# Two slots instead of three for the gathered rows of a graph network's second layer, given back tile by tile, and two groups set aside between the counted ones

## The chip, the cores and the metric

The kernel runs on one core of one Trainium2 chip. The metric is device time in microseconds (us) from start to end of one execution, all in one launch; less is better.

## The reference, cut to what matters

```python
N, E, D, R = 6250, 200000, 256, 8     # nodes, edges, features, edge types
# dst is sorted: dst = N * u**2, so low nodes have many edges and high ones few
h  = relu(layernorm(x))
agg = segment_sum(h[src], dst)
x  = x + relu(((1 + eps) * h + agg) @ W1 + b1) @ W2 + b2              # layer 1
h  = relu(layernorm(x))
msg = (h @ weight[r] for each type r)[edge_type, src]                 # layer 2
x  = x + segment_sum(msg, dst) * 0.5**0.5 + bias + (h @ loop_weight) * 0.5**0.5
```

## The kernel before, in words

The 200,000 sorted edges are cut into tiles of 128 and groups of 8 tiles (196 groups; the last, number 195, has 3 tiles). A group's edges can be summed in one of two ways.

**Gathering.** GpSimd (POOL) issues one indirect DMA for each tile (`gather`, L828, issue at L836), which fetches the 128 source rows of 256 floats from DRAM into a slot of the tile `rows`. There are three slots of 8 tiles (`SLOTS`, L117). TensorE (PE) multiplies the rows by a one-hot matrix that ScalarE (ACT) has made, and so adds them up by destination node (layer 1: L1855, layer 2: L1934). In layer 2 the one-hot tells 8 types and 16 nodes apart, and the sums come in bins of 8, 4, 2 or 1 tiles (`BIN_REGIONS`, L315): for each bin PE does all tiles of the first half of the features, then of the second half, and raises the semaphore `s_bin`. VectorE (DVE) adds each bin to a ring of sums (L1608).

**Counting.** For the first groups, whose nodes have many edges, PE builds a matrix of how often each source node points to each destination (L1792 in layer 1; L1784 in layer 2, four matmuls a tile, from a key tile made by DVE at L1381 and added up by DVE at L1417), and multiplies it densely with all of h (L1808, L1821, 49 matmuls for one "super" of bins). Counted groups need no gather. In layer 2 these are groups 0 to 24 (`HG1`, L184); 25 to 195 are gathered, 171 in all.

**Order.** Layer 2 is written as rounds of 8 steps, one gathered group to a round (`scatter_typed`, L1925; the loop at L1978). A planner with fixed costs (`hot_tables`, L36) decides ahead how many tiles are counted and how many dense matmuls are done in each step; counting and dense work end by round 107. The gathered groups go in the order 26, 27, ..., 195, and then group 25, which is "set aside" (`ASIDE1`, `order1`, L190): its nodes belong to the first 128, which are held in a sum of their own. Once the last edge of a block of 128 nodes has been added, the block is finished at the end of that round (`final`, L1953): PE multiplies by the loop weight (L1962, 4 matmuls) and the 8 type weights (L1974, 32 matmuls), DVE adds the rest, SP stores. There are 49 such finals, three to ten rounds apart at first, one in two rounds late. The last three are of block 47 after round 169, of block 48 after round 170, and of block 0 in round 171.

**Slots.** Before the first tile of a group POOL waits until the group that had the slot is done: in layer 2 for the last bin of the group three before (L832). PE waits at the start of a group until all its tiles have landed (L1931); in the last group it waits tile by tile. PE's and DVE's programs are in fixed order, so a wait holds everything behind it on that engine. POOL has nothing else to do in layer 2 than these gathers.

```python
                b = seq % SLOTS
                former = seq - SLOTS
                if 0 <= former < NR:
                    pool.wait_ge(s_group, former + 1)
                elif former >= NR:
                    pool.wait_ge(s_bin, first_bin[former - NR + 1])
```

Of the kernel before, what the change touches and what calls it, by code (L numbers as in the profile page):

```python
# [100 lines left out]
def gnn_program(nc, x, src, dst, edge_type, W1, b1, W2, b2, eps, Wrel, rel_bias, Wloop, out):  # L101
# [81 lines left out]
    B1, W1N = 4, 16  # L183
    HG1 = 25  # L184
    HT1 = HG1 * KT
    KEYS1 = R * NA * B1
    KB = KEYS1 // 4
    NE1 = 2
    NR1 = NG - HG1
    order1 = list(range(HG1 + ASIDE1, NG)) + list(range(HG1, HG1 + ASIDE1))  # L190
    REGIONS1 = ((0, 56, 8), (56, 112, 4), (112, HT1, 2))
    bins1, supers1 = hot_layout(N, E, REGIONS1, W1N, B1)
    NBIN1, NSUP1 = len(bins1), len(supers1)
    starts1 = [bins1[a][0] for a, _ in supers1]
# [4 lines left out]
    assert node_at(HT1) + W1N + 8 < P and DENSE == NA  # L199

# [76 lines left out]
    def staged_by(s):  # L277

        return dense_done(s - 1) // DENSE

    def turned_by(s):

        return staged_by(s - 1)

# [3 lines left out]

    assert all(dense1_by[min(dense1_at[i] + 4, len(dense1_by) - 1)] <= (i + 1) * DENSE for i in range(NSUP1))
    assert all(dense_by[min(dense_at[i] + 4, NSLOT - 1)] <= (i + 2) * DENSE for i in range(NSUP))  # L290
# [10 lines left out]
    def ring_needs(g, tiles):  # L301
# [28 lines left out]
    def final_ready(j):  # L330

        for r in range(1, NR1 - ASIDE1):
            if node_at((HG1 + ASIDE1 + r) * KT) - DRIFT >= P * (j + 1):
                return r
        return NR1 - ASIDE1

# [35 lines left out]
    def group_of(seq):  # L372
        return order0[seq] if seq < NR else order1[seq - NR]

    def rows_count(seq):

        return 16 * sum(tiles_of(group_of(n)) for n in range(seq % SLOTS, seq + 1, SLOTS) if n != NR - 1)

# [8 lines left out]
    with ExitStack() as ctx:  # L387
# [32 lines left out]
        zero1 = sb("zero1", [P, 1])  # L420
        check = sb("check", [P, 2, 20])
        bound = sb("bound", [P, 2, 20])
        broken = check
# [79 lines left out]
        homes += [(more[:], 3), (tiles_at(keys[:, 0:3 * D], 3), 3), (tiles_at(lows[:, HT1:HT1 + 2 * D], 2), 2),  # L503
                  (tiles_at(local[:].rearrange("p g k -> p (g k)")[:, 0:3 * D], 3), 3),
# [4 lines left out]
        home_start = [sum(n for _, n in homes[:k]) for k in range(len(homes))]  # L509
        assert len(h1_at) == NT and HT1 + 2 * D <= HT and 3 * D <= min(HT, NR * KT)  # L510

# [299 lines left out]
        def _(pool):  # L811
# [69 lines left out]
        def _(act):  # L881
# [55 lines left out]
            def make_nodes(m):  # L937

                if m >= 1:
                    act.wait_ge(s_noded, m)  # L940
                low = NN * m if NN * m < HT else NN * m - HT
# [167 lines left out]
        def _(dve):  # L1109
# [11 lines left out]
            for n, most in ((0, W - 1), (1, W - 1), (2, W - 1), (3, WD - WB), (4, WB - 1), (5, DRIFT),  # L1121
                            (6, WS - 1), (7, WS - 1), (8, WS - 1), (9, B1 - 1), (10, W1N - B1), (11, P - W1N),
                            (12, P * (JOINT + 1) - 1), (13, P - 1), (14, P - WS)) + tuple(
                                (16 + n, w - 1) for n, (_, _, w) in enumerate(WIDTHS[:-1])):
                nc.vector.memset(bound[:, 0, n:n + 1], float(most))
# [138 lines left out]
            def hot_spans(row, op):  # L1264
                nc.vector.tensor_reduce(check[0:1, row, 10:11], offs1_f, axis=AX.X, op=op)
                nc.vector.tensor_reduce(check[0:1, row, 11:12], starts1_f, axis=AX.X, op=op)
                nc.vector.tensor_reduce(check[0:1, row, 3:4], offs_f, axis=AX.X, op=op)
# [5 lines left out]
            def drifts():  # L1273

                for i, (a, _) in enumerate(supers):
                    nc.vector.memset(drift[:, i:i + 1], -node_at(bin_start[a]))
                for n, g in ((12, HG + ASIDE), (13, HG1 + ASIDE1), (14, HG1 + ASIDE1 - 1), (15, HG)):
                    for row in range(2 if n == 15 else 1):
                        nc.vector.tensor_copy(check[0:1, row, n:n + 1], base_i[:, g:g + 1])
# [16 lines left out]
            def deferred(k):  # L1296
# [6 lines left out]
                if k == 3:  # L1303
                    dve.wait_ge(s_spans, 2)
                    nc.vector.scalar_tensor_tensor(out=flat_typed[:, 0:HT1], in0=highs[:, 0:HT1], scalar=float(B1),
                                                   in1=flat_typed[:, 0:HT1], op0=ALU.mult, op1=ALU.add
                                                   ).then_inc(s_key1, 1)
                    dve.wait_ge(s_key1, 1)
# [8 lines left out]
                if k == 18:  # L1317
                    aside = bin_at[(HG1 + ASIDE1) * KT]
                    nc.vector.tensor_scalar(bins_i[:, aside:], bins_i[:, aside:], RING - 1, None, ALU.bitwise_and)
# [49 lines left out]
            def make(t):  # L1369
# [11 lines left out]
                nc.vector.tensor_scalar(e_key1[:, (t - HT) % NE1], iota_h[:], flat_typed[:, t - HT:t - HT + 1], None,  # L1381
                                        ALU.is_equal).then_inc(s_made, 1)
# [360 lines left out]
        def _(pe):  # L1743
# [168 lines left out]
            def scatter_typed(r, q):  # L1912

                seq = NR + r
                b = seq % SLOTS
                if q == 0:
# [159 lines left out]
```

## Time and profile before

| What | us |
|---|---|
| median of 3 runs | 2855.49 (2853.82 to 2856.26) |
| the profiled execution, its own time | 2850.51 |
| its span, first to last instruction | 2848.6 |
| PE / POOL / ACT / DVE busy in the span | 2439.7 / 2084.2 / 1443.9 / 1324.3 |
| of POOL: 2142 indirect DMAs of L836 | 2052.5 |

A busy time is the sum of the instructions' durations; matmuls are pipelined and overlap a little. "Idle before" names what ended an idle time: `<-issue` means that the engine waited for nothing that the profile shows. Layer 1 fills the first 1050 us or so, layer 2 the rest. Round and group r of layer 2 below are counted from 0 in the order of gathering.

### The profile page before, as it was taken

The numbers are of one execution on the slowest core, as the hardware profiler recorded it, in microseconds if no ns is written. First come the engines' busy times: TensorE is split into PE (matmuls) and PEld (weight loads), VectorE is DVE, ScalarE is ACT, GpSimd is POOL, SyncE is SP. The second block draws the span as 40 slices with busy tenths as digits, with TensorE's granted clock in tenths as the row PEclk, the third lists the DMA queues.
The fourth block names the chain that finished last, engine by engine and source line by source line (L and its number), as shares of the span: only waits on it lengthen the run. The fifth ranks groups of instructions, "written<-read, shape, count | busy, mean of one in ns | idle before, by whom it ended". The sixth has DMA issues, their size and how long they took to land.

```text
span 2848.6 us, 47957 instructions
## 1 busy us (share of the span) xinstructions
PE 2439.7 (86%) x15058; PEld 2182.9 (77%) x15058; DVE 1324.3 (46%) x3459; ACT 1443.9 (51%) x3300; POOL 2084.2 (73%) x2160
## 2 busy tenths in 40 slices
PE   2888999999999985778889788899889788788888
PEld 1788889988888884667778677788778777777777
DVE  7866666766676633332332534433431233333332
ACT  7766565555444324455454654554544444444443
POOL 4777777777777667777777777777767777777774
PEclk8578999999999987889999999999999889899999
DMA  8444444444444436333333333333333334343442
GB/s 249 126 120 119 117 125 124 128 127 123 130 129 124 120 105 207 117 104 106 108 106 108 112 108 113 111 109 113 104 98 107 117 114 120 114 117 116 121 117 77
DMA packets 162449, 342.47 MB, mean 120 GB/s; under 512 B 39627, under 2 KB 92809, under 8 KB 162194
## 3 DMA queue, kind: packets, MB, share of 16 engines
q0 software_dynamic: 102912, 280.90, 34.2%
q1 hardware_dynamic: 58604, 56.08, 6.2%
q10 hardware_dynamic: 678, 2.40, 0.3%
q8 instruction: 122, 2.00, 0.3%
q14 instruction: 133, 1.09, 0.1%
HBM read 311.95 MB, written 27.27 MB: 119 GB/s over the span
## 4 chain that ended last, share of the span: by engine, by line
POOL 39%; PE 34%; issue 15%; DVE 5%; ACT 4%; DMA 2%; DVEq 2%; SPq 0%; ACTq 0%
POOL rows L836 39%; PE psum L1934 8%; PE psum L1974 6%; PE psum L1808 5%; PE psum L1821 5%; PE psum L1855 4%; PE psum L1784 2%; PE psum L1792 1%; DMA rows<-h_rows,src_idx 1%; ACT big L1040 1%; PE psum L1962 1%; PE psum L1884 1%; DVE e_keys L1374 1%; DVE big L1608 1%; PE psum L1877 1%
## 5 line engine op out<-in xcount | busy, mean ns | idle before, releaser
L836 POOL DMA_INDIRECT rows<-h_rows,src_idx x2142 | 2052.5, 958 | 697.6 <-issue 639.1
L1934 PE MATMUL psum<-onehot,rows 128*128 128x128 f32 x5452 | 834.2, 300 | 259.5 <-DMA rows<-h_rows,src_idx 195.8
L1934 PEld LDWEIGHTS psum<-onehot,rows 128*128 128x128 f32 x5452 | 788.0, 212 | 335.4 <-DMA rows<-h_rows,src_idx 217.2
L994 ACT ACTIVATE onehot<-iota_p,typed 128x128 f32<-128x128 f32 x1368 | 417.9, 388 | 434.6 <-PE psum L1934 433.6
L1608 DVE TENSOR_TENSOR big<-big,psum 128x256 f32 x788 | 332.1, 421 | 603.9 <-PE psum L1934 478.3
L1855 PEld LDWEIGHTS psum<-onehot,rows 128*128 128x128 f32 x3116 | 492.4, 210 | 48.7 <-DMA rows<-h_rows,src_idx 16.6
L1855 PE MATMUL psum<-onehot,rows 128*128 128x80 f32 x3116 | 484.3, 285 | 16.0 <-DMA rows<-h_rows,src_idx 13.3
L1808 PE MATMUL psum<-big 128*128 128x256 f32 x1372 | 397.7, 390 | 4.2 <-DVE big L1400 4.2
L1974 PE MATMUL psum<-store,big 128*128 128x256 f32 x1568 | 346.4, 379 | 0.0
L949 ACT ACTIVATE e_node<-e_far,one 128x512 f16<-128x512 f16 x246 | 177.6, 722 | 318.9 <-PE psum L1792 196.6
L1974 PEld LDWEIGHTS psum<-store,big 128*128 128x128 f32 x1568 | 297.9, 190 | 40.6
L943 ACT ACTIVATE e_far<-iota_h,lows 128x128 f16<-128x128 f16 x984 | 312.8, 389 | 5.1 <-DVE keys L1188 1.5
L1400 DVE TENSOR_TENSOR big<-big,psum 128x490 f32 (+3 forms) x383 | 224.3, 586 | 176.3 <-PE psum L1792 117.8
L1792 PE MATMUL psum<-e_keys,e_node 128*128 128x490 f16 (+3 forms) x784 | 253.0, 356 | 45.3 <-DVE e_keys L1374 27.0
L1808 PEld LDWEIGHTS psum<-big 128*128 128x128 f32 x1372 | 255.1, 195 | 23.8 <-DVE big L1400 5.4
L1374 DVE TENSOR_SCALAR e_keys<-iota_h,keys 128x490 f16<-128x490 f16 (+3 forms) x784 | 240.4, 340 | 14.2 <-PE psum L1792 13.9
L1381 DVE TENSOR_SCALAR e_keys<-iota_h,typed 128x1568 f16<-128x1568 f16 x200 | 130.5, 653 | 176.8 <-PE psum L1784 175.5
L998 ACT ACTIVATE onehot<-onehot,one 128x1024 f32<-128x1024 f32 x171 | 196.3, 1148 | 5.6
L1784 PE MATMUL psum<-e_keys,e_node 128*128 128x392 f16 x800 | 185.2, 358 | 0.0
L1821 PE MATMUL psum<-big 128*128 128x256 f32 x576 | 159.7, 384 | 10.7 <-DVE big L1417 10.7
L1056 ACT COPY big<-zero 128x2048 f32<-128x2048 f32 x49 | 92.9, 1896 | 149.1 <-PE psum L1974 149.1
L1630 DVE SCALAR_TENSOR_TENSOR w<-psum,w 128x256 f32<-128x256 f32 x49 | 20.8, 425 | 311.8 <-PE psum L1974 311.8
(186 smaller groups left out, 1604.9 us busy)
## 6 DMA issues: line engine op xcount, KB each, us to landing
rows<-h_rows,src_idx POOLq DMA_INDIRECT x2142, 2.9
h_rows<-h SPq DMA_DIRECT2D x49, 128.0 KB
rest_rows<-x SPq DMA_DIRECT2D x49, 128.0 KB
w<-rest_rows SPq DMA_DIRECT2D x49, 128.0 KB, 2.9
rows<-in_x_dram SPq DMA_DIRECT2D x12, 512.0 KB, 9.3
h_rows<-big SPq DMA_DIRECT2D x12, 512.0 KB, 5.1
x_in<-in_x_dram SPq DMA_DIRECT2D x48, 128.0 KB
out_dram<-w SPq DMA_DIRECT2D x48, 128.0 KB
```

Source lines behind the costliest of these rows:

```text
L836: pool.indirect_dma_start(out=rows[:, b, k], out_offset=None, in_=table, in_offset=bass.IndirectOffsetOnAxis(ap=of[:, k:k + 1], axis=0),). ...
L943: last = nc.scalar.activation(e_far[:, k], iota_h[:, 0:P], ACT.Square, bias=lows[:, low + k:low + k + 1])
L994: last = nc.scalar.activation(onehot[:, seq % 2, k], iota_p[:], ACT.Square, bias=typed[:, order1[r], k:k + 1], scale=-1.0)
L1374: nc.vector.tensor_scalar(e_key[:, t % NE, 0:n], iota_h[:, 0:n], keys[:, t:t + 1], None, ALU.is_equal).then_inc(s_made, 1)
L1608: nc.vector.tensor_tensor(cols, cols, bank[bin_bank[n]][:, 0:C * P].rearrange("p (r w) -> p r w", r=C * R), ALU.add).then_inc(s_binned, 1)
L1784: mm = nc.tensor.matmul(bank[COUNT1[b]][:, 0:KB], e_node[:, t // NN % 2, t % NN], e_key1[:, (t - HT) % NE1, b * KB:(b + 1) * KB], start=t ...
L1792: nc.tensor.matmul(bank[COUNT[n % 2]][:, 0:cols], e_node[:, t // NN % 2, t % NN], e_key[:, t % NE, 0:cols], start=t == a, stop=t == z - 1) ...
L1808: mm = nc.tensor.matmul(bank[DENSED[i % 2]][:, 0:D], cnt[:, i % 2, a], h[:, a], start=a == 0, stop=a == NA - 1)
L1821: mm = nc.tensor.matmul(bank[DENSED1][:, 0:D], cnt1[:, a].rearrange("p r w -> p (r w)"), h1_at[a], start=a == 0, stop=a == NA - 1)
L1855: mm = nc.tensor.matmul(of[:, c * W:(c + 1) * W], rows[:, b, k, c * P:(c + 1) * P], onehot[:, seq % 2, k, 0:W], start=k == 0, stop=k == ti ...
L1934: mm = nc.tensor.matmul(of[:, c * P:(c + 1) * P], rows[:, b, k, c * P:(c + 1) * P], onehot[:, seq % 2, k], start=first_one, stop=last_one)
L1974: last = nc.tensor.matmul(bank[FRONT][:, 0:D], of, wrel[:, c, r], start=False, stop=c == C - 1 and r == R - 1)
```

## The change

Layer 2 uses two of the three slots (`rows` keeps its size). Layer 1 is as before. POOL no longer waits for the whole group that had the slot, but before each tile that opens a bin of that former group, for that bin. Groups 22 and 23 are set aside and gathered last, in place of group 25; 24 and 25 are counted instead. So 24 groups are counted in place of 25 (192 tiles for 200), and 172 are gathered in place of 171. The planner lays the counting out anew; the rounds 0 to 169 gather the same groups in the same order, with the same finals. Then come round 170 with group 22, its end with the final of block 48, round 171 with group 23, and the final of block 0 in round 172. The checks that DVE makes of the lists in layer 1 are split accordingly.

```diff
-    ASIDE, ASIDE1 = 2, 1
+    ASIDE, ASIDE1 = 2, 2
...
-    HG1 = 25
-    HT1 = HG1 * KT
+    LOW1, MORE1 = 22, 2
+    FIRST1 = LOW1 + ASIDE1 + MORE1
+    HT1 = (LOW1 + MORE1) * KT
...
-    NR1 = NG - HG1
-    order1 = list(range(HG1 + ASIDE1, NG)) + list(range(HG1, HG1 + ASIDE1))
-    REGIONS1 = ((0, 56, 8), (56, 112, 4), (112, HT1, 2))
+    NR1 = NG - LOW1 - MORE1
+    order1 = list(range(FIRST1, NG)) + list(range(LOW1, LOW1 + ASIDE1))
+    REGIONS1 = ((0, 56, 8), (56, 112, 4), (112, LOW1 * KT, 2), (FIRST1 * KT - MORE1 * KT, FIRST1 * KT, 2))
+
+    def counting(tile):
+
+        return tile if tile < LOW1 * KT else tile - ASIDE1 * KT
+
+    def counted_tile(n):
+        return n if n < LOW1 * KT else n + ASIDE1 * KT
...
-    BIN_REGIONS = ((HT1, 296, 8), (296, 392, 4), (392, 592, 4), (592, 784, 2), (784, 1128, 2),
+    BIN_REGIONS = ((LOW1 * KT, (LOW1 + ASIDE1) * KT, 8), (FIRST1 * KT, 296, 8), (296, 392, 4), (392, 592, 4), (592, 784, 2), (784, 1128, 2),
                    (1128, 1176, 1), (1176, NG * KT, 1))
...
+    def slot_of(seq):
+
+        return seq % SLOTS if seq < NR else (seq - NR) % 2
+
+    def former_in(seq):
+
+        return max((n for n in range(max(seq - SLOTS, 0), seq) if slot_of(n) == slot_of(seq)), default=None)
...
+    def bins_for(seq, k):
+
+        tile = order1[seq - NR] * KT + k
+        return next(n for n, (a, z) in enumerate(type_bins) if a <= tile < z) + 1
...
             def gather(seq, g, table, of):
-                b = seq % SLOTS
-                former = seq - SLOTS
-                if 0 <= former < NR:
+                b, former = slot_of(seq), former_in(seq)
+                if former is not None and former < NR:
                     pool.wait_ge(s_group, former + 1)
-                elif former >= NR:
-                    pool.wait_ge(s_bin, first_bin[former - NR + 1])
                 for k in range(tiles_of(g)):
+                    if former is not None and former >= NR and (
+                            k < tiles_of(group_of(former)) and (k == 0 or bins_for(former, k) != bins_for(former, k - 1))):
+                        pool.wait_ge(s_bin, bins_for(former, k))
                     pool.indirect_dma_start(
...
-                for a, z, step in ((0, HG1, NA * B1), (HG1, GB, WS)) if b == 0 else ((0, GB, WS),):
+                for a, z, step in ((0, LOW1, NA * B1), (LOW1, LOW1 + ASIDE1, WS), (LOW1 + ASIDE1, FIRST1, NA * B1),
+                                   (FIRST1, GB, WS)) if b == 0 else ((0, GB, WS),):
...
-                nc.vector.tensor_reduce(check[:, row, 9:10], flat_typed[:, 0:HT1], axis=AX.X, op=op)
-                nc.vector.tensor_reduce(check[:, row, 6:7], flat_typed[:, HT1:(NG - 1) * KT], axis=AX.X, op=op)
+                for n, a, z in ((9, 0, LOW1), (19, LOW1 + ASIDE1, FIRST1), (20, LOW1, LOW1 + ASIDE1), (6, FIRST1, NG - 1)):
+                    nc.vector.tensor_reduce(check[:, row, n:n + 1], flat_typed[:, a * KT:z * KT], axis=AX.X, op=op)
```

## Rows read from the trace of the kernel before

**Rows 1.** Busy time of each engine in stretches of layer 2 (x: instructions), granted clock

```profile
core 0: us, PE busy (x) PEld busy (x) DVE busy (x) ACT busy (x) POOL busy (x), PEclk, DMA share, GB/s
1072.80:1193.30 120.50, 80.72 (x505) 66.40 (x506) 41.50 (x71) 60.40 (x154) 92.75 (x92) 0.81 0.57 175
1193.30:1434.60 241.30, 194.54 (x1214) 167.88 (x1213) 78.28 (x154) 120.99 (x289) 183.76 (x189) 0.90 0.36 105
1434.60:1689.70 255.10, 220.76 (x1373) 193.94 (x1371) 89.09 (x184) 132.97 (x297) 194.09 (x200) 0.95 0.37 109
1891.40:2193.30 301.90, 268.90 (x1685) 240.72 (x1684) 106.38 (x229) 153.14 (x330) 214.95 (x225) 0.98 0.36 105
2193.30:2523.20 329.90, 267.45 (x1550) 243.31 (x1550) 103.88 (x246) 147.92 (x328) 249.50 (x265) 0.90 0.40 116
```

**Rows 2.** Waits of layer 2 from 1095 us on: total us, times, longest

```profile
POOL rows L836 <- issue: 402.1, 1320, 0.3
POOL rows L836 <- PE psum L1934: 26.7, 26, 5.5
...
PE psum L1934 <- DMA rows<-h_rows,src_idx: 176.6, 66, 5.5
PE psum L1934 <- DVE big L1608: 53.4, 37, 2.1
```

**Rows 3.** Waits in the stretches that start at 1072, 1891 and 2193 us

```profile
PE psum L1934 <- DMA rows<-h_rows,src_idx: 44.2, 10, 19.2
...
POOL rows L836 <- PE psum L1934: 20.8, 7, 5.5
...
PE psum L1934 <- DMA rows<-h_rows,src_idx: 55.5, 19, 5.0
```

**Rows 4.** The gathers of layer 2 (L836), one by one: duration in ns, landing

```profile
L836 POOL DMA_INDIRECT rows<-h_rows,src_idx x1363: 942/946/1886, 1072.8 to 2816.0; - x195
...
DMA to landing us min/median/max: 2.7/2.8/3.9
```

**Rows 5.** The gathered matmuls of layer 2 (L1934), one by one

```profile
L1934 PE MATMUL psum<-onehot,rows x5452: 272/275/583, 1087.5 to 2828.1; 128*128 128x128 f32 x195
```

**Rows 6.** Timeline of PE at the end of round 87 and in round 88: start, us

```profile
1990.61 7.07 PE L1974 MATMUL psum<-store,big 128*128 128x256 f32 x32
1997.52 0.61 PE L1934 MATMUL psum<-onehot,rows 128*128 128x128 f32 x4
...
1999.71 0.61 PE L1934 MATMUL psum<-onehot,rows 128*128 128x128 f32 x4
...
2006.91 1.50 PE L1934 MATMUL psum<-onehot,rows 128*128 128x128 f32 x12
```

**Rows 7.** Timeline of POOL: first and last tile of group 90, first of 91

```profile
1992.97 0.95 POOL L836 DMA_INDIRECT rows<-h_rows,src_idx  x1 [0.30 <-issue]
...
2001.73 0.95 POOL L836 DMA_INDIRECT rows<-h_rows,src_idx  x1 [0.30 <-issue]
2007.79 0.94 POOL L836 DMA_INDIRECT rows<-h_rows,src_idx  x1 [5.12 <-PE psum L1934]
```

**Rows 8.** Costs of one counted tile, from the groups of layer 2 by form

```profile
L1417 DVE TENSOR_TENSOR big<-big,psum 128x392 f32 x260 | 130.3, 570 | 44.1 <-PE psum L1784 37.8 <-issue 6.3
L1381 DVE TENSOR_SCALAR e_keys<-iota_h,typed 128x1568 f16<-128x1568 f16 x198 | 129.3, 653 | 176.8 <-PE psum L1784 175.5
```

**Rows 9.** Timeline, a counted tile's matmuls among gathered ones

```profile
1192.57 0.83 PE L1784 MATMUL psum<-e_keys,e_node 128*128 128x392 f16 x4
1193.07 1.03 PEld L1934 LDWEIGHTS psum<-onehot,rows 128*128 128x128 f32 x8
1193.23 1.05 PE L1934 MATMUL psum<-onehot,rows 128*128 128x128 f32 x8
```

**Rows 10.** Timeline of the end, rounds 169 to 171

```profile
2815.98 0.94 POOL L836 DMA_INDIRECT rows<-h_rows,src_idx  x1 [0.30 <-issue]
...
2817.47 7.07 PE L1974 MATMUL psum<-store,big 128*128 128x256 f32 x32
...
2824.60 3.74 PE L1934 MATMUL psum<-onehot,rows 128*128 128x128 f32 x32
...
2828.17 1.03 PE L1962 MATMUL psum<-store,bias_r 128*128 128x256 f32 x4
...
2836.79 1.13 PE L1962 MATMUL psum<-store,bias_r 128*128 128x256 f32 x4 [0.46 <-ACT bias_r L1049]
...
2837.75 7.07 PE L1974 MATMUL psum<-store,big 128*128 128x256 f32 x32
```

**Rows 11.** The checks of layer 1 on DVE

```profile
L1244 DVE TENSOR_REDUCE check<-typed 128x1 f32<-128x1360 f32 x2 | 3.1, 1555 | 0.0
L1243 DVE TENSOR_REDUCE check<-typed 128x1 f32<-128x200 f32 x2 | 0.7, 350 | 0.0
```

More of the change, by code:

```diff
@@ L188, in gnn_program @@
     NE1 = 2
-    NR1 = NG - HG1
-    order1 = list(range(HG1 + ASIDE1, NG)) + list(range(HG1, HG1 + ASIDE1))
-    REGIONS1 = ((0, 56, 8), (56, 112, 4), (112, HT1, 2))
+    NR1 = NG - LOW1 - MORE1
[5 more added lines that the diff above has]
+        return n if n < LOW1 * KT else n + ASIDE1 * KT
     bins1, supers1 = hot_layout(N, E, REGIONS1, W1N, B1)
+    bins1 = [(counting(a), counting(z - 1) + 1) for a, z in bins1]
     NBIN1, NSUP1 = len(bins1), len(supers1)
-    starts1 = [bins1[a][0] for a, _ in supers1]
     HOT1 = 105
@@ L198, in gnn_program @@
     assert HT1 <= QUARTER and HT1 <= HT and HT1 % NN == 0 and KEYS1 % 4 == 0 and KB <= 512 and R % 4 == 0
-    assert node_at(HT1) + W1N + 8 < P and DENSE == NA
+    assert node_at(FIRST1 * KT) + 8 < P and LOW1 * KT % NN == 0 and ASIDE1 * KT % NN == 0 and DENSE == NA
     all_bins = bins + [(HT + a, HT + z) for a, z in bins1]
@@ L281, in turned_by @@
     def turned_by(s):
-        return staged_by(s - 1)
+        return staged_by(s - 1 if s < LATE else s - 3)
     def supers_by(s):
         return turned_by(s - 1)
-    assert all(dense1_by[min(dense1_at[i] + 4, len(dense1_by) - 1)] <= (i + 1) * DENSE for i in range(NSUP1))
+    assert all(dense1_by[min(dense1_at[i] + 6, len(dense1_by) - 1)] <= (i + 1) * DENSE for i in range(NSUP1))
     assert all(dense_by[min(dense_at[i] + 4, NSLOT - 1)] <= (i + 2) * DENSE for i in range(NSUP))
@@ L332, in final_ready @@
         for r in range(1, NR1 - ASIDE1):
-            if node_at((HG1 + ASIDE1 + r) * KT) - DRIFT >= P * (j + 1):
+            if node_at((FIRST1 + r) * KT) - DRIFT >= P * (j + 1):
                 return r
@@ L373, in group_of @@
         return order0[seq] if seq < NR else order1[seq - NR]
+    def slot_of(seq):
+        return seq % SLOTS if seq < NR else (seq - NR) % 2
+    def former_in(seq):
+        return max((n for n in range(max(seq - SLOTS, 0), seq) if slot_of(n) == slot_of(seq)), default=None)
     def rows_count(seq):
-        return 16 * sum(tiles_of(group_of(n)) for n in range(seq % SLOTS, seq + 1, SLOTS) if n != NR - 1)
+        return 16 * sum(tiles_of(group_of(n)) for n in range(seq + 1) if slot_of(n) == slot_of(seq) and n != NR - 1)
+    def bins_for(seq, k):
+        tile = order1[seq - NR] * KT + k
+        return next(n for n, (a, z) in enumerate(type_bins) if a <= tile < z) + 1
     h0_rows = nc.dram_tensor("h0_rows", (NT * P, D), F32, kind="Internal").ap()
@@ L420, in gnn_program @@
         zero1 = sb("zero1", [P, 1])
-        check = sb("check", [P, 2, 20])
-        bound = sb("bound", [P, 2, 20])
+        check = sb("check", [P, 2, 21])
+        bound = sb("bound", [P, 2, 21])
         broken = check
@@ L502, in gnn_program @@
                       for t in range(0, n, 4)]
-        homes += [(more[:], 3), (tiles_at(keys[:, 0:3 * D], 3), 3), (tiles_at(lows[:, HT1:HT1 + 2 * D], 2), 2),
+        homes += [(more[:], 3), (tiles_at(keys[:, 0:3 * D], 3), 3), (tiles_at(lows[:, FIRST1 * KT:FIRST1 * KT + 2 * D], 2), 2),
                   (tiles_at(local[:].rearrange("p g k -> p (g k)")[:, 0:3 * D], 3), 3),
@@ L509, in gnn_program @@
         home_start = [sum(n for _, n in homes[:k]) for k in range(len(homes))]
-        assert len(h1_at) == NT and HT1 + 2 * D <= HT and 3 * D <= min(HT, NR * KT)
+        assert len(h1_at) == NT and FIRST1 * KT + 2 * D <= HT and 3 * D <= min(HT, NR * KT)
         slow_wrel = late(C * SQ, C * R * D).rearrange("p (c r d) -> p c r d", c=C, r=R)
@@ L940, in make_nodes @@
                     act.wait_ge(s_noded, m)
-                low = NN * m if NN * m < HT else NN * m - HT
+                low = NN * m if NN * m < HT else counted_tile(NN * m - HT)
                 for k in range(NN):
@@ L1265, in hot_spans @@
                 nc.vector.tensor_reduce(check[0:1, row, 10:11], offs1_f, axis=AX.X, op=op)
-                nc.vector.tensor_reduce(check[0:1, row, 11:12], starts1_f, axis=AX.X, op=op)
+                nc.vector.tensor_reduce(check[0:1, row, 11:12], starts1_f[:, 0:supers1[-1][0] + 1], axis=AX.X, op=op)
                 nc.vector.tensor_reduce(check[0:1, row, 3:4], offs_f, axis=AX.X, op=op)
@@ L1276, in drifts @@
                     nc.vector.memset(drift[:, i:i + 1], -node_at(bin_start[a]))
-                for n, g in ((12, HG + ASIDE), (13, HG1 + ASIDE1), (14, HG1 + ASIDE1 - 1), (15, HG)):
+                for n, g in ((12, HG + ASIDE), (13, LOW1 + ASIDE1), (14, LOW1 + ASIDE1 - 1), (15, HG)):
                     for row in range(2 if n == 15 else 1):
@@ L1304, in deferred @@
                     dve.wait_ge(s_spans, 2)
-                    nc.vector.scalar_tensor_tensor(out=flat_typed[:, 0:HT1], in0=highs[:, 0:HT1], scalar=float(B1),
-                                                   in1=flat_typed[:, 0:HT1], op0=ALU.mult, op1=ALU.add
-                                                   ).then_inc(s_key1, 1)
+                    for a, z in ((0, LOW1 * KT), ((LOW1 + ASIDE1) * KT, FIRST1 * KT)):
+                        last = nc.vector.scalar_tensor_tensor(out=flat_typed[:, a:z], in0=highs[:, a:z], scalar=float(B1),
+                                                              in1=flat_typed[:, a:z], op0=ALU.mult, op1=ALU.add)
+                    last.then_inc(s_key1, 1)
                     dve.wait_ge(s_key1, 1)
@@ L1317, in deferred @@
                 if k == 18:
-                    aside = bin_at[(HG1 + ASIDE1) * KT]
+                    aside = bin_at[FIRST1 * KT]
                     nc.vector.tensor_scalar(bins_i[:, aside:], bins_i[:, aside:], RING - 1, None, ALU.bitwise_and)
@@ L1380, in make @@
                 dve.wait_ge(s_count, max(HT, t - NE1 + 1))
-                nc.vector.tensor_scalar(e_key1[:, (t - HT) % NE1], iota_h[:], flat_typed[:, t - HT:t - HT + 1], None,
+                tile = counted_tile(t - HT)
+                nc.vector.tensor_scalar(e_key1[:, (t - HT) % NE1], iota_h[:], flat_typed[:, tile:tile + 1], None,
                                         ALU.is_equal).then_inc(s_made, 1)
@@ L1914, in scatter_typed @@
                 seq = NR + r
-                b = seq % SLOTS
+                b = slot_of(seq)
                 if q == 0:
```

2 lines of the change are left out of this document (1 added, 1 removed).

## The prediction, on record before the result was known

> **What bounds the kernel now.** I read the busy times by stretch first, then the waits, then single instructions, because the change touches layer 2 alone. In layer 2 the share of PE looks highest, but POOL is the engine that never rests: from 2193 to 2523 us it issues 265 indirect DMAs in 330 us [rows 1], 1.25 us each, and a gather lasts 0.95 us as a rule [rows 4] with 0.30 us of issue before it [rows 7]. POOL waited for PE only 26.7 us in all of the layer, 26 times; each holds the usual 0.30, so the true stalls are 26.7 - 7.8 = 18.9 us [rows 2], nearly all between 1891 and 2193 us [rows 3]. PE waited 176.6 us for rows [rows 2]. So POOL sets the pace, and a microsecond that POOL loses is lost at the end, unless PE is late there anyway. PE is late in one stretch, some rounds before 107 (PE 269 of 302 us busy at a clock share of 0.98) [rows 1]; and after the last gather, where 30 us of PE's work remain [rows 10].
>
> **Part 1, two slots given back by bins.** POOL may now issue a tile of group r only when PE has done the bin of group r-2 that holds the place. Before it was the whole of group r-3. Where does POOL run further ahead than that today? Group 90 shows it. POOL issued its first tile at 1992.97 us [rows 7], while PE was in the final after round 87 and began group 88 at 1997.52; the first bin of two tiles was done near 1999.0, as its eight matmuls start at 1997.52 and end before the third set at 1999.71 [rows 6]. With two slots that tile is 6.4 us too early. What queues behind it on POOL is every later gather; who waits for those is PE, at the start of group 90. On the other side, the wait of today before group 91, 5.12 us until PE had ended group 88 (twelve matmuls from 2006.91) [rows 6, 7], goes away in this form.
>
> For the sum I took such times of all 171 groups (1363 gathers from 1072.8 to 2816.0 us [rows 4]; 5452 matmuls from 1087.5 to 2828.1 us [rows 5]) and carried the delays forward by three rules: a gather starts 0.30 us after the one before it, or after the bin that frees its place; a group starts on PE when PE has done its earlier work (its measured length, waits for rows left out) and its last row has landed, 2.8 us after its issue [rows 4], so 1.85 after its end. With three slots given back whole these rules end at 2847.1 us with 19.4 us of POOL stalls, where the trace has 2848.6 and 18.9; so they describe this kernel. With two slots by bins, the stalls are 44.5 us: group 2 2.6, 11 1.1, 20 4.1, 28 1.3, 36 2.0, 37 3.0, 48 2.0, 63 1.7, 67 1.6, 79 1.0, 87 1.4, 90 4.0, 97 3.3, 99 1.1, 100 6.7, 103 4.3, 170 2.9, and 0.6 in three small ones. By stretch: 14.3 before group 48, where there was none; 27.4 in groups 48 to 107, in place of 19.4; 2.9 after. PE's own lateness shifts it by 13.7 us at round 47, 21.2 at round 107 and 22.3 at the end. **Term: +22.3.** Bounds: if two slots suffice, the 18.9 of today go, -18.9. The other end, each lead of today taken by itself with nothing carried forward: 38 groups, 103 us in sum, 9.3 the longest; most of them would be repaid by the one before, so that this is an outer bound and not a likely one. I take the carried value, because the same rules return the stalls of today.
>
> The added waits themselves: today's ride on the first gather of a group, and the gap ahead of it is the usual 0.30 us; the new ones ride in the same way, some 600 more. I cost them at nothing; the cover is that they are met before POOL comes to them.
>
> **Part 2, one more gathered group.** Eight gathers of 1.25 are 10.0 us on POOL. On PE it is 32 matmuls, 3.74 us [rows 10]. Which counts? Shifted by one group, POOL's last gather would end at 2816.9 + 10.0 = 2826.9 and land at 2828.8. PE reaches the new round 171 only after the final of block 48, which starts at 2828.17 and takes 1.03 + 7.07 less their overlap, until some 2836 [rows 10]. So 7 us of PE's work hide the group's gathers: that is what setting a group aside buys. **Term: +3.7**; 10.0 is the bound if the cover is gone.
>
> **Part 3, eight counted tiles fewer.** Four matmuls of a counted tile keep PE from 1192.57 to 1193.23, 0.66 us [rows 9]; eight are 5.3 us. DVE is spared 8 x 0.65 and four bins x 4 x 0.57, 14 us [rows 8], mostly beside other work. PE's relief only counts where PE is late; the stretch before round 107 is about half of that. **Term: -3**, bounds 0 and -10 (with DVE's evacuations that PE now and then waits for). The planner's new layout moves the same matmuls between rounds; I put it at 0, give or take 5.
>
> **Part 4, checks on DVE in layer 1.** Two passes that take 1.555 + 0.350 us become four over the same columns [rows 11]; with the split key step and lists, some eight short operations of 0.2 to 0.35, 2 us, at the start of layer 1. DVE is not its bound; 0, bound +2.
>
> **Sum.** 22.3 + 3.7 - 3 = +23.0 on the profiled execution, whose own time was 2850.5 us around a span of 2848.6. The median of the runs is 2855.5, 5 us above it; the differences of this sum are taken to the median: **2878.5 us**.
>
> **The rivals.**
> *Two slots suffice (faster).* Tile-wise giving back frees the place as soon as it is used, POOL's stalls of today vanish and no new ones come: -18.9 + 3.7 = -15, 2840 us. For it: stalls of whole groups stand in rows 2, and in late rounds POOL is never more than a group and a half ahead. Against it: the lead at group 90, ahead of even the first bin of 88 [rows 6, 7]. It decides if PE has ended the first bin of group r-2 at every place where POOL opens group r. The Trainium skill speaks for this rival: "Trainium Kernel Development and Optimization", Best Practices, asks for double buffering to overlap DMA with compute, which two slots are; by it the third would be worth nothing.
> *The early stalls are repaid.* POOL stalls before PE's late stretch anyway, 18.9 us [rows 2]; the 13.7 us of the first 48 groups could hide in those, if PE catches up by then. 23 - 14 = +9, 2864 us. Against it: PE waits for rows up to about 1600 us, so it moves with POOL.
> *PE's clock gives way.* In the stretch from 1072 us PE waits 44.2 us for rows and is granted 0.81; from 2193 us, 55.5 us and 0.90 [rows 1, 3]. As the clock has the two levels 1.2 and 2.4 GHz, 0.81 of 120 us is 46 us at the low one, 0.90 of 330 is 66 us: about 1.1 us low for each waited. 22 us of new waits make 24 us low and 12 us more of work; all on the path, with the outer end of the planner's term, +36, 2891 us. The Trainium skill has this as a rule that speaks against the change: "TensorE: Matmul & The Clock Gate", HAM oscillation, says that waits for DMA between groups of matmuls bring the throttle back each time; by it this rival's sum holds.
> *The change doesn't do what it says*: the lists' checks fail and the slow path runs, several times as long. The new windows have as many nodes as the old; 1 in 100, left out of the range.
>
> **How the numbers follow.** Forecast 0.60; repaid 0.16; clock 0.15; two slots suffice 0.06; the rest, near no change, 0.03. Two tenths of a per cent is 5.7 us, about what a measurement of this kernel can tell from no change. The forecast's own range is the planner's 5, the counted tiles' -7 and +3 and the carried stalls' 8: 2866 to 2890. The repaid case (2864) and the clock case (2891) join it: 2861 to 2894. Faster has the one rival, 0.06; same 0.04; slower 0.90.
>
> **What would show it.** In the profile after: POOL's stalls on PE's gathered matmuls between 35 and 55 us (18.9 before) with the first of them before 1500 us, at groups 2, 11, 20 and 36; POOL again at 1.25 us a tile after 2193 us plus the shift; round 107 some 20 us later; from the last gather's end to the span's end about 25 us in place of 32 (3.7 more of PE's work, 10.0 less of cover). If the stalls are few and the end still late, part 1 is wrong and the planner's layout or the tail is at work; if the stalls are there and the end is not late, POOL was not the bound.

## The result: 2881.3 us, and the profile of the kernel after

The changed kernel takes 2881.29 us (median of 4 runs, 2879.64 to 2883.27) beside 2854.65 us for the kernel before (4 runs, 2851.64 to 2856.26), a ratio of 1.0094 with a 95% interval of 1.0081 to 1.0106. It is 26.6 us slower; 23 were forecast. The profiled execution took 2880.32 us around a span of 2878.5, so the span is 29.9 us longer than before.

Busy times of layer 2, cut at POOL's first gather of groups 0, 48 and 108 and at its last gather's end (columns as in rows 1):

```profile
1071.00:1579.60 508.60, 395.91 (x2406) 340.06 (x2407) 159.94 (x304) 249.23 (x595) 374.66 (x384) 0.88 0.41 120
1579.60:2210.80 631.20, 547.60 (x3447) 487.49 (x3446) 226.77 (x486) 320.84 (x699) 460.97 (x481) 0.98 0.37 107
2210.80:2856.70 645.90, 527.50 (x3067) 473.75 (x3068) 211.58 (x502) 286.82 (x628) 480.33 (x507) 0.92 0.40 115
2856.70:2878.50 21.80, 17.56 (x97) 15.37 (x95) 1.33 (x4) 2.68 (x4) 0.03 (x1) 0.97 0.07 20
```

In the trace of before the same stretches last 494.9, 625.6, 623.6 and 31.7 us, at granted clocks of 0.89, 0.98, 0.90 and 1.00. The first stretch has lost 13.7 us, the second 5.6. The third is 22.3 longer: 10.0 are the eight gathers of the new group, and 11.3 are five halts of POOL that are described below. The tail is 9.9 shorter. POOL's own work in the second is the same to 0.4 us: the loss is in its idle time, not in slower gathers.

The waits from 1095 us on (columns as in rows 2):

```profile
POOL rows L858 <- issue: 372.6, 1156, 2.5
...
PE psum L1959 <- DMA rows<-h_rows,src_idx: 227.0, 79, 7.4
...
POOL rows L858 <- PE psum L1959: 89.5, 198, 3.6
PE psum L1959 <- DVE big L1633: 40.9, 31, 2.1
```

They answer to [rows 2]. PE's waits for rows grew from 176.6 to 227.0 us; the bound has moved further onto POOL. POOL's waits on PE went from 26.7 to 89.5 us, but over 198 instructions, each with the usual 0.30 in it. Counted gap by gap, with 0.305 taken off each, the gaps behind the matmuls of PE hold 26.7 us of true stalls. The first line shows what was not foreseen: waits "on issue" whose longest is 2.5 us, where it was 0.3 before. POOL's timeline shows one, then a wait on PE at group 90, the place of [rows 7]:

```profile
start us, us, engine line op out<-in xcount [idle before <-releaser]
1219.44 0.94 POOL L858 DMA_INDIRECT rows<-h_rows,src_idx  x1 [0.30 <-issue]
1220.69 0.95 POOL L858 DMA_INDIRECT rows<-h_rows,src_idx  x1 [0.30 <-issue]
1223.97 0.95 POOL L858 DMA_INDIRECT rows<-h_rows,src_idx  x1 [2.33 <-issue]
...
2016.54 0.95 POOL L858 DMA_INDIRECT rows<-h_rows,src_idx  x1 [0.30 <-issue]
2021.00 0.95 POOL L858 DMA_INDIRECT rows<-h_rows,src_idx  x1 [3.51 <-PE psum L1959]
```

The line at 1223.97 is the second tile of group 14. No semaphore wait stands before it, yet POOL idles 2.33 us. It goes on 3.28 us after the gather before it began, and 4.53 us after the last gather of group 13 did (1219.44). Gathers themselves are as before:

```profile
L858 POOL DMA_INDIRECT rows<-h_rows,src_idx x1371: 941/949/1891, 1071.0 to 2855.8; - x196
...
DMA to landing us min/median/max: 2.7/2.8/3.5
```

There are exactly 12 such **stops**, at the second tile of groups 14, 28, 42, ..., 168, that is every 112 gathers, of 2.0 us as a rule beyond the usual gap: 25.4 us in all. In the last four the tile also opens a bin, and two of them (groups 126 and 168) stand in the trace as waits on PE; they are counted as stops. The one of group 126 is longer than the rest, 3.1 us. The trace of before has none, in either layer.

PE's timeline shows what a stop ends with. PE was waiting for the last rows of group 13 (the gather of 1219.44), and for those of group 125 (the gather of 2391.91):

```profile
1222.22 2.07 PE L1959 MATMUL psum<-onehot,rows 128*128 128x128 f32 x8 [2.92 <-DMA rows<-h_rows,src_idx]
...
2391.91 0.95 POOL L858 DMA_INDIRECT rows<-h_rows,src_idx  x1 [0.30 <-issue]
2393.16 0.95 POOL L858 DMA_INDIRECT rows<-h_rows,src_idx  x1 [0.30 <-issue]
2395.74 3.56 PE L1959 MATMUL psum<-onehot,rows 128*128 128x128 f32 x16 [3.61 <-DMA rows<-h_rows,src_idx]
2397.50 0.95 POOL L858 DMA_INDIRECT rows<-h_rows,src_idx  x1 [3.39 <-PE psum L1959]
```

POOL goes on 1.75 us after PE's start in the one case and 1.76 in the other, although the second landing came a microsecond late (3.8 us after its issue). By the semaphore events of the trace, all 12 stops end 1.79 to 1.81 us after the last gather of the group before has landed.

POOL's account: its last gather ends 39.8 us later (2856.7 for 2816.9). Layer 2 began 1.8 us earlier; the idling beyond the usual gaps is 33.3 us more (26.7 on PE and 25.4 of stops, in place of 18.8 on PE); the new group is 10.0; the gathers were together some 1.7 shorter. The end of the trace, answering to [rows 10]:

```profile
2843.80 7.07 PE L1999 MATMUL psum<-store,big 128*128 128x256 f32 x32
...
2850.93 3.74 PE L1959 MATMUL psum<-onehot,rows 128*128 128x128 f32 x32
...
2855.36 7.07 PE L1999 MATMUL psum<-store,big 128*128 128x256 f32 x32
...
2855.78 0.95 POOL L858 DMA_INDIRECT rows<-h_rows,src_idx  x1 [0.30 <-issue]
...
2862.27 3.73 PE L1959 MATMUL psum<-onehot,rows 128*128 128x128 f32 x32
...
2867.65 7.07 PE L1999 MATMUL psum<-store,big 128*128 128x256 f32 x32
```

The new last group costs PE 3.73 us, and the final of block 48 covers the landing of its rows: PE passes from that final to the group without idling. The tail behind the last gather's end is 21.8 us, where 31.7 were before.

### The profile page after: what moved, and what is told of

Same layout as the page of the kernel before. It is cut to its first block, busy times and chain, and to the rows that moved or that the text cites. A ratio compares the mean times of both kernels' runs of the same rounds, so it can differ in the third digit from the quotient of the medians.

```text
span 2878.5 us, 47925 instructions
## 1 busy us (share of the span) xinstructions
PE 2440.1 (85%) x15058; PEld 2181.0 (76%) x15058; DVE 1315.0 (46%) x3451; ACT 1443.7 (50%) x3299; POOL 2094.9 (73%) x2168
## 4 chain that ended last, share of the span: by engine, by line
PE 45%; POOL 26%; issue 12%; DMA 6%; DVE 6%; ACT 3%; DVEq 2%; SPq 0%; ACTq 0%
POOL rows L858 26%; PE psum L1959 14%; PE psum L1999 11%; PE psum L1833 5%; DMA rows<-h_rows,src_idx 5%; PE psum L1846 5%; PE psum L1880 4%; PE psum L1809 2%; PE psum L1817 1%; DVE big L1633 1%; PE psum L1987 1%; DVEq L1612 1%; ACT big L1062 1%; DVE e_keys L1398 1%; PE psum L1902 1%
## 5 line engine op out<-in xcount | busy, mean ns | idle before, releaser
L1398 DVE TENSOR_SCALAR e_keys<-iota_h,keys 128x490 f16<-128x490 f16 (+3 forms) x784 | 243.1, 343 | 16.4 <-PE psum L1817 15.8
L1809 PE MATMUL psum<-e_keys,e_node 128*128 128x392 f16 x768 | 178.8, 359 | 0.0
```

The costliest lines, as they stand in the source:

```text
L1398: nc.vector.tensor_scalar(e_key[:, t % NE, 0:n], iota_h[:, 0:n], keys[:, t:t + 1], None, ALU.is_equal).then_inc(s_made, 1)
L1809: mm = nc.tensor.matmul(bank[COUNT1[b]][:, 0:KB], e_node[:, t // NN % 2, t % NN], e_key1[:, (t - HT) % NE1, b * KB:(b + 1) * KB], start=t ...
```

## The experiments

"Stalls" below are POOL's gaps in layer 2 less 0.305 each, without the stops, counted gap by gap in the trace of each run. The runs below were made beside other runs of the kernel before, whose median there was 2849.7 to 2853.6; so ratios are compared, not times. One per cent is 28.5 us.

**1. Two slots, but three semaphores.** The slots alternate as in the change; the gathers of group r raise semaphore r mod 3, as before.

```diff
+    def sem_of(seq):
+        return seq % SLOTS
...
-                    ).then_inc(... else s_rows[b], 16)
+                    ).then_inc(... else s_rows[sem_of(seq)], 16)
...
-                        pe.wait_ge(s_rows[b], rows_count(seq))
+                        pe.wait_ge(s_rows[sem_of(seq)], rows_count(seq))
```

> The changed kernel; its two slots stay, but the gathers of layer 2 count on three semaphores in turn (group number modulo 3), as before the change. In the changed profile POOL stops 12 times for some 2.3 us with no semaphore wait shown, always at the second gather of groups 14, 28, ..., 168, 112 gathers apart; the kernel before has none. Semaphore theory: POOL holds at every 112th gather of its queue until the gathers in flight have landed if they count on the semaphore that the gather 112 places earlier used; with two semaphores 14 groups are an even number of turns, so they always do; with three they don't. Then all 12 stops vanish, POOL's waits on PE rise towards the 44 us of the carried sum (from 27.5), and the time falls by 8 to 20 us from 2881, to 2861 to 2873. Slot theory (the stops come from the slot's address in SBUF or the number of slots): the 12 stops stay and the time is 2881 within 3.

Measured: 2864.59 us (6 runs), ratio 1.0047 [1.0032, 1.0063]. The waits of its trace:

```profile
POOL rows L862 <- issue: 352.1, 1155, 0.5
PE psum L1963 <- DMA rows<-h_rows,src_idx: 206.5, 80, 7.3
POOL rows L862 <- PE psum L1963: 88.6, 199, 4.1
```

The longest wait on issue is 0.5 us: the stops are gone, the waits on PE are not (stalls of 30.9 us at 16 places). Half of the slowdown (0.47 of 0.94%, 13 us, give or take 6) comes of two semaphores in place of three, although both kernels wait for the same gathers at the same places. The two profiled executions differ by more, 20.5 us of span: the changed kernel's has the 25.4 us of stops, this one has 4.2 us more of stalls.

**2. Three slots, given back whole; the groups of the change.**

```diff
-        return seq % SLOTS if seq < NR else (seq - NR) % 2
+        return seq % SLOTS
...
+                elif former is not None:
+                    pool.wait_ge(s_bin, first_bin[former - NR + 1])
                 for k in range(tiles_of(g)):
-                    if former is not None and former >= NR and (
-                            k < tiles_of(group_of(former)) and (k == 0 or bins_for(former, k) != bins_for(former, k - 1))):
-                        pool.wait_ge(s_bin, bins_for(former, k))
```

> The changed kernel with three slots in layer 2, given back whole, three semaphores; the two groups set aside and the new counting stay. If the slots are the whole cause: stalls of POOL on PE back to about 19 us, no stops at every 112th gather, and the time within 6 us of the kernel before (2850 to 2860), since the added group costs 3.7 us and the eight counted tiles fewer give 3. If the added group or the planner's new layout costs: 2862 or more.

Measured: 2847.18 us (10 runs), ratio 0.9996 [0.9985, 1.0006]; no stops, stalls of 18.1 us. What is left of the change here (two groups set aside, eight counted tiles fewer, the new layout, the checks) is -1 us, give or take 3. The rest, 0.98% or 28 us, is the slots by bins with their semaphores; of it 0.51%, 15 us, give or take 5, are the slots alone (experiment 1 against this one).

**3. The kernel before with two slots by bins.** `slot_of`, `former_in` and `bins_for` as in the change, put into the kernel before, with its 171 groups:

```diff
-                b = seq % SLOTS
-                former = seq - SLOTS
...
+                b, former = slot_of(seq), former_in(seq)
...
-                elif former >= NR:
-                    pool.wait_ge(s_bin, first_bin[former - NR + 1])
                 for k in range(tiles_of(g)):
+                    if former is not None and former >= NR and (
+                            k < tiles_of(group_of(former)) and (k == 0 or bins_for(former, k) != bins_for(former, k - 1))):
+                        pool.wait_ge(s_bin, bins_for(former, k))
```

> The kernel before with two slots given back by bins and two semaphores; one group set aside, 25 groups counted, as before. If the slots are the whole cause: the 12 stops are there, POOL's waits on PE are 20 to 35 us, and the time is 2875 to 2890, as the changed kernel's. If the change's other parts matter, the time is under 2868.

Measured: 2886.46 us (4 runs), ratio 1.0125 [1.0106, 1.0144]; stalls of 34.6 us at 17 places and 12 stops of 25.7 us, at the same places. The slots with their two semaphores cost 36 us here; the groups of the change give 9 back, give or take 6, where with three whole slots they gave 1. The two effects are not simply additive, but the sign is the same.

**4. Seven, four and eight semaphores.** The stops in a two-semaphore kernel are 112 gathers apart. One theory was that a gather waits for the one 112 before it when both raise the same semaphore. With three semaphores taking turns by groups, groups r and r-14 never share one, nor with four or eight; with two they do, and also with seven. So the kernel before, three slots, had the gathers of layer 2 raise seven new semaphores in turn, and in one run each four and eight:

```diff
+    def sem_of(seq):
+        return seq % SLOTS if seq < NR else SLOTS + (seq - NR) % 7
```

> The kernel before, three slots given back whole, but the gathers of layer 2 count on seven semaphores in turn (group modulo 7), so that a group and the one 14 before it share one. Nothing else differs. Semaphore theory: the stops of some 2.3 us at every 112th gather appear, 11 or 12 of them, though three slots are there, and the time rises by 15 to 26 us, to 2870 to 2881. Slot theory: no stop, the time within 3 us of the kernel before.

> The kernel before, three slots given back whole, the gathers of layer 2 on four semaphores in turn. Stops at every 112th gather would say that POOL looks there at a gather 4 or 8 groups back; none, that it is 2, 10 or 14 groups back, or that the number of gathers on one semaphore counts. The time is the kernel before's within 5 us without stops, 10 to 26 us more with.

> As the run with four, with eight semaphores in turn. Stops here and with four say 8 groups back (64 gathers); stops with four alone, 4 groups back; none here nor with four leaves 2, 10 or the number of gathers on one semaphore. The time is the kernel before's within 5 us without stops.

Measured: with seven, 2850.03 us (10 runs), ratio 0.9996 [0.9987, 1.0006], no stops, stalls of 17.3 us. With four 2854.18 and with eight 2850.01 us (one run each), no stops. Sharing alone does not make a stop: seven share as two do, and don't stop. These kernels have three slots; a stop that needs both the sharing and two slots is not excluded by them. More than three semaphores give nothing.

**5. One more gather ahead of layer 2, on a semaphore of its own**, to move the count of the queue by one:

```diff
+            pool.wait_ge(s_group, NR)
+            pool.indirect_dma_start(
+                out=rows[:, 2, 0], out_offset=None, in_=h1_rows,
+                in_offset=bass.IndirectOffsetOnAxis(ap=src_idx[:, 0, 0:1], axis=0),
+            ).then_inc(s_extra, 16)
             for n, g in enumerate(order1):
```

> The changed kernel with one gather more ahead of layer 2 (128 rows into the unused third slot, on a semaphore of its own), so that every 112th gather is now the first of groups 14, 28, ... instead of the second. At that place the gathers still in flight are those of the group before, on the other semaphore. If POOL holds for what is in flight on the semaphore of a gather an even number of groups back: those have landed, the 12 stops vanish, and the time falls to 2862 to 2872, near the three semaphores' 2864.6. If POOL simply waits there for the gather before, whatever its semaphore: 12 stops of about 2 us stay, at the first gathers, and the time stays 2879 to 2886.

Measured: 2880.27 us (4 runs), ratio 1.0094 [1.0073, 1.0115]. The 12 stops stay at the second tile of groups 14, 28, ..., one gather later in the queue's own count. The forecasts had named the first tile, or no stop. Here is the first, on the second tile of group 14:

```profile
1224.12 1.19 POOL L859 DMA_INDIRECT rows<-h_rows,src_idx  x1 [0.30 <-PE psum L1965]
1227.41 0.94 POOL L859 DMA_INDIRECT rows<-h_rows,src_idx  x1 [2.10 <-issue]
```

So the stops don't come at a fixed count of all gathers of the queue.

**6. Two other semaphores.** The change, with layer 2 on two new ones, which begin at 0:

```diff
+    def sem_of(seq):
+        return seq % SLOTS if seq < NR else SLOTS + (seq - NR) % 2
```

> The kernel after, with layer 2's gathers on two new semaphores in place of the first two of layer 1's three. If the stops of about 2.05 us come of two semaphores taking turns, whichever they are, there are again 12, 112 gathers apart, and the time is 2881 +- 4. If they hang on the count that a semaphore has reached (the first has 264 gathers behind it when layer 2 begins, and stops come at its gathers 321, 377, ...), the period stays and the place moves: at the 41st gather of the new first one, the first tile of group 10, or another place than the second tile of group 14. If they hang on the two semaphores' being used by both layers, there are none, and the time is 2857 +- 5.

Measured: 2879.66 us (one run), 12 stops of 24.4 us at the same places, other stalls of 26.4. Neither layer 1's use of the semaphores nor the value they have reached matters.

**7. The extra gather of 5, raising the first of the two semaphores.**

```diff
-            ).then_inc(s_extra, 16)
+            ).then_inc(s_rows[0], 16)
```

> The kernel after, with one more gather of 128 rows ahead of layer 2 that raises the first of the two semaphores (PE's counts take it in). If the stop hangs on the number of gathers on this semaphore, all 12 come one tile earlier: at the first tile of groups 14, 28, ..., with no change of their length (2.05 us). If it hangs on the place in the program or on time, they stay at the second tile. Time 2881 +- 4 in both cases.

Measured: 2889.06 us (one run). Neither forecast held. There is no stop at group 13 or 14; eleven come at the second tile of groups 27, 41, 55, ..., 167. The period is still 112 gathers, but the place has moved by one group, so the stop now falls on the other semaphore:

```profile
1354.39 0.95 POOL L859 DMA_INDIRECT rows<-h_rows,src_idx  x1 [0.30 <-issue]
1357.68 0.94 POOL L859 DMA_INDIRECT rows<-h_rows,src_idx  x1 [2.34 <-issue]
```

Read with 5 and 6, this says that the stop depends on how the gathers are dealt out over the semaphores within layer 2, and not on their number alone. The second tile of a group is the gather behind the one that changed semaphore. The eleven stops sum to 22.4 us and the stalls to 37.5, 10.8 more than in the kernel after. With one run it is open whether that belongs to the edit.

**8. The change with three slots given back by bins** (one line of it undone; three semaphores with it).

```diff
-        return seq % SLOTS if seq < NR else (seq - NR) % 2
+        return seq % SLOTS
```

> The changed kernel with three slots and three semaphores in layer 2, but given back by bins. If giving back by bins is of use with three slots: POOL's waits on PE fall from 18 us (whole) to some 10, and the time is 2 to 8 us under the 2847 of three slots given back whole. If not, the same within 3 us.

Measured: 2838.92 us (4 runs), ratio 0.9947 [0.9927, 0.9967], the fastest of all, faster than both kernels. No stops, stalls of 10.8 us at 4 places. Beside experiment 1 it has one thing more, the third slot: 1.0047 against 0.9947, 1.00% or 28 us, give or take 7. Beside experiment 2, which gives the same slots back whole, it is 0.49% or 14 us faster, where 2 to 8 were expected.

**9. The kernel before with three slots given back by bins**, its groups unchanged:

```diff
-                elif former >= NR:
-                    pool.wait_ge(s_bin, first_bin[former - NR + 1])
                 for k in range(tiles_of(g)):
+                    if former >= NR and (
+                            k < tiles_of(group_of(former)) and (k == 0 or bins_for(former, k) != bins_for(former, k - 1))):
+                        pool.wait_ge(s_bin, bins_for(former, k))
```

> The kernel before, with its three slots given back bin by bin in place of whole, nothing else. If giving back by bins is worth its 8 us with three slots whatever the groups set aside, the time is 2843 +- 4 beside about 2852 for the kernel before (ratio 0.997) and POOL's stalls fall from 19 to about 11 us. If the gain came of the two groups set aside together with it, 2850 +- 3 (ratio 1.000).

Measured: 2843.46 us (10 runs), ratio 0.9975 [0.9964, 0.9986]; stalls of 8.4 us at 2 places. Giving back by bins is worth 7 us by itself. The groups of the change give 8 more on top of it (0.9947 against 0.9975), give or take 6.

**10. The change with its two slots given back whole**, the edit of experiment 2 without its first two lines.

> The kernel after, with its two slots given back whole: POOL waits before a group's first tile until PE has done the last bin of the group two before. The replay that gave the forecast's 44.5 us of stalls for two slots by bins gives 149.7 us for this form and an end 99.4 us later than by bins. So about 2881 + 100 = 2981 us, range 2940 to 3000 (the replay put the stalls by bins 18 us too high). If the two slots' cost lay mainly in the two semaphores and little in the slots, the whole form would add no more than 10 to 20 us: 2890 to 2900. If the 12 stops of about 2 us hang on POOL's running ahead, fewer of them show, as PE's bins stop it first.

Measured: 2975.95 us (4 runs), ratio 1.0426 [1.0399, 1.0452]. The waits of its trace:

```profile
POOL rows L857 <- issue: 420.3, 1308, 3.4
...
PE psum L1958 <- DMA rows<-h_rows,src_idx: 284.2, 94, 7.9
...
POOL rows L857 <- PE psum L1958: 138.6, 50, 8.9
```

Fifty waits hold 138.6 us. The form by bins saves 3.32%, 95 us, of what two slots cost; the replay had said 99. The stalls are 123 us, for 149.7 in the replay. Of the 12 stops nine are whole. Those of groups 42, 70 and 168 are short: 0.34, 0.86 and 1.25 us beyond the usual gap, where the first tile of the group had been held by PE for 2.55, 1.19 and 0.85. POOL's timeline at group 70, from the last tile of group 69:

```profile
1848.63 0.95 POOL L857 DMA_INDIRECT rows<-h_rows,src_idx  x1 [0.30 <-issue]
1851.07 0.94 POOL L857 DMA_INDIRECT rows<-h_rows,src_idx  x1 [1.49 <-PE psum L1958]
1853.17 0.94 POOL L857 DMA_INDIRECT rows<-h_rows,src_idx  x1 [1.16 <-issue]
```

The second tile goes 2.10 us after the first, before the first can have landed, and 4.54 after the last tile of the group before; in the kernel after it was 4.53. So the landing of the gather just before it does not end the stop. Here too the stops end 1.80 to 1.81 us after the landing of the last gather of the group before, on the other semaphore; that of group 42 alone goes on 2.35 after it, since its first tile had been held for 2.55 us, longer than a stop lasts. So a hold on the first tile is taken off the stop. Why 0.34 us remain at group 42 is open.

## Why the prediction was nearly right in its number, and where a step missed

*The bound, POOL.* Held. The third slot is worth 28 us (experiments 1 and 8), and PE's waits for rows grew by 50 us.

*Term 1, the slots, +22.3.* The mechanism held: stalls came at groups 2, 11, 28, 36, 48, 79, 87, 90, 97, 100 and 103 as the replay had placed them, with 3.51 us of idling at group 90 for 4.0 + 0.3 forecast. Six of the 17 named places (20, 37, 63, 67, 99, 170) had none, four unnamed ones had some (4, 53, 76, 83), and group 100 had 0.4 us in place of 6.7. In experiment 3, which has the groups and the layout that the replay was made for, 14 of the 17 came, group 100 with 4.6 us. Group 107 starts on POOL 17.5 us later (2200.75 for 2183.27), and 14.1 us of that are stops; some 20 were forecast from stalls on PE alone. The step that was mis-sized is the sum of the stalls on PE: 26.7 us, in place of 44.5 (34.6 in experiment 3, and 30.9 in experiment 1, which has no stops). Only 7.7 of them lie before group 48 (14.3 forecast), 19.0 in groups 48 to 107 (27.4 forecast, 18.7 in the trace of before), none after (2.9). The sign that POOL's waits on PE's matmuls would be 35 to 55 us was missed. The replay gives each round of PE one length and each bin an even share of it; that this made it too high is argued and not shown. For slots given back whole it hit well (99 forecast, 95 measured).

*"I cost them at nothing", the added waits.* Here a term was missing. The waits themselves are cheap: experiments 8 and 9 have them all and are faster. But two slots also meant two semaphores for the rows: the kernel raises `s_rows[b]`, and `b` is now the number of one of two slots. I read that as a renaming. It cost 13 us (experiment 1), with 12 stops of 25.4 us on POOL; without them there were 4.2 us more of stalls on PE.

*Term 2, the group more, +3.7, and term 3, the counted tiles, -3.* Together with the layout +0.7 was forecast. Measured: -1 with three slots whole (experiment 2), -8 with three by bins (8 against 9), -9 with two by bins (3 against the change). The group's matmuls last 3.73 us and the cover held, as the timeline of the end shows. Where POOL waits for bins the net is thus -8 or -9. With the group's 3.7 taken out, some 12 us come of PE's relief and the planner's new layout together, which no run separates; -3 and 0 were forecast, with -10 and -5 as outer ends. PE's waits for DVE's sums fell in each of the three pairs: from 53.4 to 42.6 us, from 56.1 to 46.4, and from 50.9 to 40.9. That fits the relief by fewer evacuations which the prediction named, but does not show it.

*The tail.* 25 us were forecast, 21.8 came. The final of block 47 starts on PE at 2843.80, where the last gather starts at 2855.78, ten microseconds of them the new group's; without these PE is 2.0 us ahead of it. Before, the same final started at 2817.47, 1.49 us behind the last gather's start [rows 10]. So PE arrived with 3.5 us less of backlog, which the forecast had kept. From that final to the one of block 0 PE needs 23.9 us (2843.80 to 2867.65) in place of 20.3: 3.6 more, for the 3.7 of term 2.

*The sum.* By ratios of the runs: groups -1, two slots by bins for three whole +15, two semaphores +13, together 27 for the 26.6 measured. The forecast had +0.7, +22.3 and 0. That it came within 4 us is luck: two errors were opposite, the stalls too high and the stops not there at all. With three semaphores the same change costs 13 us (experiment 1), below the 23 forecast.

*The rivals.* "Two slots suffice" fell. The third slot is worth 1.00% (experiments 1 and 8). The Trainium skill ("Trainium Kernel Development and Optimization", Best Practices) asks for double buffering to overlap DMA with compute; here a third buffer was worth having. "Early stalls are repaid": the stretch up to group 48 lost 13.7 us, and the next did not return them. It lost 5.6 more. It holds 8.1 us of stops, with stalls on PE of 15.8 us beside 18.7 before; in experiment 1, which has no stops, they were 20.0, so nothing was repaid there. "PE's clock gives way": the granted clock was 0.922 over the run beside 0.921 before, although PE waited 50 us more for rows; by stretches it was 0.88 for 0.89, 0.98 for 0.98 and 0.92 for 0.90. From 1095 us on PE fell to the lower level of 1.2 GHz 54 times for 249 us, beside 51 times for 248. What fell is the rival's price of 1.1 us low for each microsecond waited: the waits grew longer, but hardly more in number (PE idled for over 2 us 59 times, beside 51). The rival's own terms, 23 and 12, make 35; the 36 that it gives is a slip. The Trainium skill ("TensorE: Matmul & The Clock Gate", HAM oscillation) says that waits for DMA bring the lower clock back each time, and the trace agrees: each of PE's 20 idle times of over 4 us (18 before) had such a fall in it or right behind it.

## What to carry to other kernels

Before a buffer is taken away, ask of the trace how far its filling engine runs ahead of the release at each place, carry the delays forward, and take the result as a size, not as a number good to a few microseconds. Giving a buffer back piece by piece is worth having in itself (7 us with three slots, 14 with the groups of the change, 95 us with two), but it did not replace a slot: the best version keeps three slots and gives them back by bins, 0.53% faster than the kernel before. Count semaphores as a resource of their own: where fewer buffers also mean fewer completion semaphores for GpSimd's gathers, keep the old number of semaphores (three here, in place of two), and look in the profile for waits "on issue" that are longer than the rest.

## What the hardware showed that was not expected

With the indirect gathers of a layer dealt by groups of eight onto two semaphores in turn, POOL halts every 112 gathers for 2.0 us beyond its usual 0.30 as a rule (up to 3.3 where a landing was late). It does so at the second gather behind a change of semaphore, and goes on 1.80 us after the last gather on the other semaphore has landed, mostly 4.5 us after its issue: so in 70 of the 71 stops of the six traces that have them (1.79 to 1.81), late landings included. Where PE had held the first gather of the group, the end of the stop stayed tied to that landing (experiments 7 and 10). It happens with the two old semaphores (change, experiments 3 and 5) and with two new ones (6), and in no run with three, four, seven or eight. Shown not to be the cause: a count of all gathers of the queue (5), the value or earlier use of the semaphores (6), a semaphore shared with the gather 112 before, with three slots (4). One extra gather on one of the two moves the place by a whole group (7). What inside the chip counts to 112, and why three semaphores avoid it, stays open. Two semaphores with three slots were not tried, since PE's counts would then no longer tell which group has landed.
